# Inverse norms of the Fourier phase: from ten VectorE instructions a tile to one GpSimd power

## The chip, the cores and the metric

The program runs on all eight cores of one Trainium2 chip. Each core works on its own eighth of the batch and no core waits for another. The time is the device time of the slowest core in microseconds (us). Five engines run side by side on a core, each taking its own instructions strictly in the order written, and they wait for one another through semaphores: PE (TensorE), DVE (VectorE), ACT (ScalarE), POOL (GpSimd) and SP (SyncE, which here issues the DMAs).

## What is computed

Two decoder layers on x of 64 x 64 x 256, each with self-attention, cross-attention and a feed-forward part, with a layer norm behind each. The change lies in the self-attention of the second layer, which attends in the Fourier domain:

```python
q = (x @ W_q.T).reshape(B, S, H, hd)
kv = (x @ W_kv.T).reshape(B, S, H, hd)
qf = jnp.fft.fft(q, axis=-1)
kvf = jnp.fft.fft(kv, axis=-1)
qf = _l2_normalize_complex(qf)      # z / sqrt(sum(abs(z) ** 2))
kvf = _l2_normalize_complex(kvf)
kvf = jnp.cumsum(kvf, axis=1)
values_hat = jnp.fft.ifft(qf * kvf, axis=-1).real.astype(x.dtype)
return values_hat.reshape(B, S, D) @ W_o.T
```

H and hd are 16, so a row of x has 16 norms for q and 16 for kv: 32 columns for a tile of 128 rows.

## The kernel before, in words

A core has 512 rows of x, kept in `x_res` as four tiles of 128 rows by 256 columns, and each phase (ALIBI, WIDE, FFN, FOURIER, CROSS, EXPERTS with its ROUTING) goes over these four tiles. The phases overlap: while tile 0 is in FOURIER, tiles 2 and 3 are still in FFN, and tile 0 is in CROSS while tile 2 is in FOURIER. Next to this, ROUTING and EXPERTS need the expert weights as the sum of two float16 parts: `split_weights` loads 32 pieces through four staging buffers, ACT makes the high part (lines 578, 579) and POOL the low part (`w_lo`, line 584).

The order of the work on each engine is written out by hand in the table `DUE`: for every step of every phase a number for each tile, and `schedule` sorts an engine's steps by these numbers. The numbers set the order alone; what releases a step are its semaphores. A step stays in its place in its engine's row, so one that waits holds up all that is sorted behind it.

`fourier_attention` goes through these steps for a tile (u is the tile, buffers alternate by u % 2):

- PE `x_turned` (line 1298) transposes the tile, ACT copies it out (1343), PE `coefs` (1303) projects to 512 columns in PSUM, ACT `square` (1338) squares them.
- DVE `norms` (1359) sums the squares to 32 columns, `fa_norms`.
- DVE `invert` turns them into inverse square roots in `fa_inverse`: a guess on the integer bits (line 1371) and three Newton rounds of three instructions each (1375, 1377, 1380). Each of the ten waits for the one before it on the semaphore `fa_inv`. `DUE` holds 16 numbers for it, four for each tile, so that other steps can lie between the rounds.
- DVE `normed` (1396) multiplies the 512 columns by the inverses, PE `turned` (1315, 1318) transposes q and takes the running sum of kv, ACT copies q out (1351), DVE `products` (1388, 1389, 1390) multiplies, POOL `cross` (1284) adds two of the products, PE `projected` (1330) projects back, and DVE `sum` (1401) adds the residual and takes the statistics (273, 275).
- POOL `rstd` gets the layer norm's inverse deviation (lines 287 and 289; 289 is a power too, of one column), and DVE `apply` (296) writes the tile of `x_res`, which CROSS takes up (`quantise`, 858 to 868).

POOL has the same kind of steps of FFN and CROSS between these: `rstd` of FFN, whose result FFN's `apply` on DVE waits for (296 again, with the even buffers), `rows` (950, 1140), `round` (1135) and `shift` (935), which makes the scores of CROSS ready for the exponential. POOL has one more power, in ROUTING: line 1446 raises e to nine columns.

```python
def norm_rstd(k, pool, ph, u):
    ln, p = k.ln[ph % 2], u % 2
    pool.wait_ge(ln.moments, count(ph, u))
    pool.tensor_scalar(ln.rs[:, p, :], ln.mv[:, p, 1:2], EPS, None, ALU.add).then_inc(ln.eps, 1)
    pool.wait_ge(ln.eps, count(ph, u))
    pool.tensor_tensor(ln.rs[:, p, :], ln.rs[:, p, :], k.half[:, 0:1], ALU.pow).then_inc(ln.rstd, 1)
```

Of the kernel before, what the change touches and what calls it, by code (L numbers as in the profile page):

```python
# [19 lines left out]
P = 128  # L20
# [1238 lines left out]
def fourier_attention(k, ph):  # L1259
# [93 lines left out]
    def vector(e, part, t):  # L1353
        u, p = t, t % 2
        if part == "apply":
            norm_apply(k, e, ph, u, k.x[:, u, :])
        if part == "norms":
            e.wait_ge(s.squared, u + 1)
            e.tensor_reduce(n2[:, p].rearrange("p (s h) -> p s h", s=2),  # L1359
                            sq.rearrange("p (s r h) -> p s h r", s=2, h=H), X, ALU.add).then_inc(s.norm2, 1)  # L1360
        if part == "invert":


            u, step = divmod(t, 1 + NEWTON)
            p = u % 2
            y, product, at = inverse[:, p], newton[:, p], (1 + 3 * NEWTON) * u + 3 * step - 2
            if step == 0:
                e.wait_ge(s.norm2, u + 1)
                if past(u - 1):
                    e.wait_ge(s.normed, u - 1)  # L1370
                e.tensor_scalar(y.bitcast(I32), n2[:, p].bitcast(I32), -0.5, float(RSQRT_GUESS), ALU.mult,
                                ALU.add).then_inc(s.inv, 1)
            else:
                e.wait_ge(s.inv, at)
                e.tensor_tensor(product, y, y, ALU.mult).then_inc(s.inv, 1)  # L1375
                e.wait_ge(s.inv, at + 1)
                e.scalar_tensor_tensor(out=product, in0=product, scalar=-0.5, in1=n2[:, p], op0=ALU.mult,  # L1377
                                       op1=ALU.mult).then_inc(s.inv, 1)
                e.wait_ge(s.inv, at + 2)
                e.scalar_tensor_tensor(out=y, in0=product, scalar=1.5, in1=y, op0=ALU.add,  # L1380
                                       op1=ALU.mult).then_inc(s.inv, 1)
        if part == "products":
            e.wait_ge(s.qt_out, u + 1)
            if past(u - 1):
                e.wait_ge(s.y_done, u - 1)
            if past(u):
                e.wait_ge(s.p_sum, u)
            e.tensor_tensor(cr[:, 0, :], qt[:, 0, :], C[:, P:D], ALU.mult).then_inc(s.p_cross, 1)
            e.tensor_tensor(cr[:, 1, :], qt[:, 1, :], C[:, 0:P], ALU.mult).then_inc(s.p_cross, 1)
            e.tensor_tensor(pr[:, p, 0:2, :], qt, C.rearrange("p (c n) -> p c n", c=2), ALU.mult).then_inc(s.p_main, 1)  # L1390
        if part == "normed":
            e.wait_ge(s.inv, (1 + 3 * NEWTON) * (u + 1))
            if past(u - 1):
                e.wait_ge(s.cumulated, u - 1)
            inv = inverse[:, p].rearrange("p (s h) -> p s h", s=2).unsqueeze(2).broadcast_to([P, 2, 16, H])
            e.tensor_tensor(qk[:, p].rearrange("p (s r h) -> p s r h", s=2, h=H),
                            A[p].rearrange("p (s r h) -> p s r h", s=2, h=H), inv, ALU.mult).then_inc(s.normed, 1)
# [409 lines left out]
```

## Time and profile before

| What | Value |
|---|---|
| Median of three runs | 269.32 us (268.59 to 269.41) |
| Span of the profiled execution, slowest core (core 7) | 267.5 us |
| Spans of the eight cores | 265.7 to 267.5 us |
| PE busy | 214.7 us (80%) |
| DVE busy | 182.4 us (68%), 504 instructions |
| ACT busy | 135.0 us (50%) |
| POOL busy | 93.0 us (35%), 133 instructions |

The span runs from the first to the last instruction of the core. The profiled execution has no other time of its own on the page than this span; the median of the runs lies 1.8 us above it, which is what lies around the span. A share of busy time is a mean over stages that differ: FOURIER runs from about 112 to 168 us, and from 186 us on the experts fill PE. So the rows that count are those of single stages.

### The profile page before, as it was taken

To read this page: it belongs to the slowest core of one execution; us is meant where nothing else is said; L and a number is where in the kernel's file an instruction comes from. 1 tells how busy PE (TensorE), PEld (TensorE's weight loads), DVE (VectorE), ACT (ScalarE), POOL (GpSimd) and SP (SyncE) were. 2 spreads that over 40 slices of the span, in tenths; PEclk is the share of its full clock that TensorE was granted. 3 is DMA by queue.
4 is the path that set the end of the run, shared out by engine and by line. 5 is a ranking of instruction groups with operands and counts; after the bars stand their busy time and mean duration, and the time that the engine had idled before them with its cause. 6 is when DMAs were issued, how large, how long until landed. Compare 5 with 4: busy or idle time off the path is not lost.

```text
span 267.5 us, 4913 instructions; the slowest of 8 cores (265.7 to 267.5 us)
## 1 busy us (share of the span) xinstructions
PE 214.7 (80%) x1736; PEld 161.6 (60%) x1736; DVE 182.4 (68%) x504; ACT 135.0 (50%) x307; POOL 93.0 (35%) x133
## 2 busy tenths in 40 slices
PE   5568937379999978877496767879999999999992
PEld 5446826268877645445273555555777777777681
DVE  2237757826257977899899898798847775764542
ACT  2023405298677787747339733486384323422430
POOL 2340300644157368646257347352121320300101
PEclk9989995959999997999869998799999999999998
DMA  6999980130525104222221000000000000000000
GB/s 160 293 320 338 304 206 6 38 86 2 129 64 154 34 5 118 62 64 65 59 61 31 2 1 2 0 0 2 4 1 2 3 17 2 20 2 0 21 2 20
DMA packets 10583, 18.06 MB, mean 68 GB/s; under 512 B 3648, under 2 KB 9408, under 8 KB 10048
## 3 DMA queue, kind: packets, MB, share of 16 engines
q1 hardware_dynamic: 10560, 17.76, 23.2%
q8 instruction: 14, 0.23, 0.4%
q14 instruction: 9, 0.07, 0.1%
HBM read 17.23 MB, written 0.52 MB: 66 GB/s over the span
## 4 chain that ended last, share of the span: by engine, by line
PE 42%; DVE 29%; DMA 10%; issue 8%; POOL 3%; ACT 3%; SPq 3%; POOLq 0%; DVEq 0%; ACTq 0%
PE ps L1497 13%; DMA shared<-in_ffn 10%; PE ps L1524 8%; PE ps L1018 3%; DVE x_res L296 3%; PE ps L1509 3%; PE ps L1006 2%; PE ps L772 2%; DVE ffn_amax L463 2%; DVE fa_newton L1377 2%; DVE fa_norms L1359 2%; DVE h_scores L848 1%; PE ps L674 1%; DVE ln_odd_bn L273 1%; DVE fa_newton L1375 1%
## 5 line engine op out<-in xcount | busy, mean ns | idle before, releaser
L1497 PE MATMUL ps<-w_hi,shared 128*128 128x352 f16 x192 | 42.3, 314 | 1.2 <-DVE shared L1565 1.0
L584 POOL TENSOR_TENSOR w_lo<-w_staged,w_hi 128x400 f16<-128x400 f32 x32 | 31.1, 979 | 10.6 <-ACT w_staged L579 10.5
L1533 ACT ACTIVATE ex_silu<-ps 128x176 f32<-128x176 f32 x48 | 15.1, 318 | 32.9 <-PE ps L1497 32.7
L935 POOL TENSOR_TENSOR h_scores<-h_scores,h_row_max 128x512 f32<-128x512 f32 x16 | 17.1, 1073 | 39.0 <-DVE h_row_max L851 32.1
L1565 DVE SCALAR_TENSOR_TENSOR shared<-ex_silu,ex_coefs,ps 128x176 f32<-128x176 f32 x48 | 18.6, 393 | 13.0 <-ACT ex_silu L1533 12.9
L1524 PE MATMUL ps<-w_hi,shared 128*128 128x256 f16 (+1 forms) x136 | 25.1, 273 | 0.0
L287 POOL TENSOR_SCALAR ln_odd_rstd<-ln_odd_mv 128x1 f32<-128x1 f32 x12 | 2.6, 219 | 62.6 <-DVE ln_odd_mv L275 62.6
L1497 PEld LDWEIGHTS ps<-w_hi,shared 128*128 128x128 f16 x192 | 17.6, 98 | 10.8 <-issue 3.3
L1497 PE MATMUL ps<-w_lo,shared 128*128 128x352 f16 x96 | 22.1, 312 | 0.0
L578 ACT ACTIVATE w_hi<-w_staged 128x400 f16<-128x400 f32 x32 | 17.4, 543 | 6.3 <-DMA w_staged<-in_experts 6.2
L1577 DVE TENSOR_TENSOR shared<-ps,shared 128x512 f16<-128x512 f32 (+1 forms) x20 | 12.2, 608 | 10.6 <-ACT shared L1548 10.4
L1524 PE MATMUL ps<-w_lo,shared 128*128 128x256 f16 (+1 forms) x68 | 18.5, 272 | 0.0
L832 ACT ACTIVATE h_scores<-h_scores 128x512 f32<-128x512 f32 x16 | 9.9, 629 | 15.8 <-POOL h_scores L935 15.8
L579 ACT ACTIVATE w_staged<-w_staged 128x400 f32<-128x400 f32 x32 | 17.2, 538 | 0.0
L1548 ACT CAST shared<-ps 128x512 f16<-128x512 f32 (+1 forms) x20 | 10.4, 521 | 11.5 <-PE ps L1509 10.7
L1524 PEld LDWEIGHTS ps<-w_hi,shared 128*128 128x128 f16 (+1 forms) x136 | 13.3, 98 | 2.6 <-issue 0.8
L1497 PEld LDWEIGHTS ps<-w_lo,shared 128*128 128x128 f16 x96 | 9.4, 98 | 5.0
L756 PE MATMUL ps<-early,h_x_t 128*64 128x128 f32 x64 | 5.8, 331 | 8.1 <-ACT h_q_t L811 8.0
L819 ACT COPY h_probs_t<-ps 128x512 f32<-128x512 f32 x16 | 9.0, 597 | 5.6 <-PE ps L728 5.4
L674 PE MATMUL ps<-h_k_masked,h_q_t 64*64 64x256 f32 x128 | 11.4, 484 | 0.2 <-ACT h_q_t L811 0.2
L851 DVE TENSOR_REDUCE h_row_max<-h_scores 128x8 f32<-128x512 f32 x16 | 11.0, 686 | 0.6
L715 PEld LDWEIGHTS ps<-h_x_t,early 128*128 128x128 f32 x64 | 9.2, 225 | 3.5 <-issue 3.3
(214 smaller groups left out, 539.2 us busy)
## 6 DMA issues: line engine op xcount, KB each, us to landing
w_staged<-in_experts SPq DMA_DIRECT2D x32, 200.0 KB, 2.5
shared<-in_ffn SPq DMA_DIRECT2D x1, 2048.0 KB, 27.6
shared<-in_four SPq DMA_DIRECT2D x1, 1920.0 KB, 13.7
w_late<-in_late SPq DMA_DIRECT2D x1, 1487.0 KB, 17.8
w_c<-in_c SPq DMA_DIRECT2D x1, 1024.0 KB, 21.2
early<-in_a_qk SPq DMA_DIRECT2D x1, 512.0 KB, 5.6
h_x_t<-in_x_t SPq DMA_DIRECT2D x4, 128.0 KB, 8.9
early<-in_a_vo SPq DMA_DIRECT2D x1, 512.0 KB, 7.7
```

The costliest lines, as they stand in the source:

```text
L578: nc.scalar.activation(k.w_hi[:, i * EC:(i + 1) * EC], staged, ACT.Copy, scale=W_SCALE).then_inc(s_scaled, 1)
L579: nc.scalar.activation(staged, staged, ACT.Copy, scale=W_SCALE).then_inc(s_scaled, 1)
L584: e.tensor_tensor(k.w_lo[:, cols], we[:, i % STAGED, :], k.w_hi[:, cols], ALU.subtract).then_inc(k.w_lo_done, 1)
L674: m = e.matmul(S[64 * bt:64 * bt + 64, rg, c * D:(c + 1) * D], s.qt[rows, p, c, 64 * bt:64 * bt + 64], s.kt[rows, c, :, 64 * bt:64 * bt + ...
L851: e.tensor_reduce(s.mx[:, u % 2, heads], halves(u, half), X, ALU.max).then_inc(s.maxed, 1)
L935: e.tensor_tensor(halves(u, half), halves(u, half), largest, ALU.subtract).then_inc(s.shifted, 1)
L1497: m = e.matmul(GU[i % 2][:, 0:2 * FE], xt[:, u % 2, a, n, :], gu[c][:, n, unit, :], start=(a + c + n == 0), stop=(a == 1 and n == KC - 1))
L1524: m = e.matmul(Y, ht[0:rows, a, n, :], dn[c][0:rows, n, :], start=(n + a + c == 0), stop=(a == 1 and n == NH - 1))
L1533: nc.scalar.activation(act[:, i % 2], GU[i % 2][:, 0:FE], ACT.Silu, scale=LOGIT).then_inc(s.silu, 1)
L1548: nc.scalar.copy(ht[0:rows, 0, n0:n0 + nn, :], HT[0:rows, 0:nn * P].rearrange("p (n i) -> p n i", n=nn)).then_inc(s.ht_out, 1)
L1565: e.scalar_tensor_tensor(out=h[:, u % 2, unit * FE:(unit + 1) * FE], in0=act[:, i % 2], scalar=co[:, u % 2, min(unit, E8):min(unit, E8) + ...
L1577: e.tensor_tensor(ht[0:rows, 1, n0:n0 + nn, :], HT[0:rows, 0:nn * P].rearrange("p (n i) -> p n i", n=nn), ht[0:rows, 0, n0:n0 + nn, :], AL ...
```

## The change

The power replaces the guess and the Newton rounds. For a tile there is one instruction on POOL, `fa_norms` to the power of -0.5 into `fa_inverse`, with the exponents in the tile of 32 columns that held -0.5 before. Its place in POOL's row is set by the numbers at which the first instruction of each tile's `invert` stood on DVE. DVE's row loses the ten instructions and keeps the order of the others. `norms` gains a wait for the power of two tiles before, and `normed` waits for the power.

```diff
@@ DUE, "gpsimd"
         (FFN, "rstd"): (83.7, 92.7, 93.3, 105.8),
+        (FOURIER, "invert"): (92.4, 100.7, 109.4, 119.6),
         (FOURIER, "cross"): (100.3, 109.7, 121.5, 126.7),
@@ DUE, "vector"
         (FOURIER, "norms"): (90.7, 100.1, 106.5, 115.9),
-        (FOURIER, "invert"): (92.4, 92.5, 93.1, 94.1, 100.7, 101, 101.6, 102.3, 109.4, 109.8, 110.3, 111.7,
-            119.6, 120.1, 121.3, 122.5),
@@ fourier_attention, gpsimd
+        if part == "invert":
+
+            e.wait_ge(s.norm2, u + 1)
+            if past(u - 1):
+                e.wait_ge(s.normed, u - 1)
+            e.tensor_tensor(inverse[:, p], n2[:, p], k.half[:], ALU.pow).then_inc(s.inv, 1)
@@ fourier_attention, vector
         if part == "norms":
             e.wait_ge(s.squared, u + 1)
+            if past(u - 1):
+                e.wait_ge(s.inv, u - 1)
-        if part == "invert":
...
-            if step == 0:
...
-                e.tensor_scalar(y.bitcast(I32), n2[:, p].bitcast(I32), -0.5, float(RSQRT_GUESS), ALU.mult,
-                                ALU.add).then_inc(s.inv, 1)
-            else:
-                e.wait_ge(s.inv, at)
-                e.tensor_tensor(product, y, y, ALU.mult).then_inc(s.inv, 1)
-                e.wait_ge(s.inv, at + 1)
-                e.scalar_tensor_tensor(out=product, in0=product, scalar=-0.5, in1=n2[:, p], op0=ALU.mult,
-                                       op1=ALU.mult).then_inc(s.inv, 1)
-                e.wait_ge(s.inv, at + 2)
-                e.scalar_tensor_tensor(out=y, in0=product, scalar=1.5, in1=y, op0=ALU.add,
-                                       op1=ALU.mult).then_inc(s.inv, 1)
         if part == "normed":
-            e.wait_ge(s.inv, (1 + 3 * NEWTON) * (u + 1))
+            e.wait_ge(s.inv, u + 1)
```

The changed program's lines stand five lower than those of before in what both have ahead of the Fourier phase (287 becomes 282), and the power is its line 1280.

POOL's row where tile 0's power goes in, before. `ln_even_rstd` is FFN's inverse deviation, here of tile 1 and then of tile 2:

```order
L1140 TENSOR_TENSOR x_res<-x_res,w_late 128x256 [waits ff_rounded]
L584 TENSOR_TENSOR w_lo<-w_staged,w_hi 128x400 [waits sw_scaled]
L287 TENSOR_SCALAR ln_even_rstd<-ln_even_mv 128x1 [waits ln_even_moments]
L289 TENSOR_TENSOR ln_even_rstd<-ln_even_rstd,minus_half 128x1 [waits ln_even_eps]
L287 TENSOR_SCALAR ln_even_rstd<-ln_even_mv 128x1 [waits ln_even_moments]
L289 TENSOR_TENSOR ln_even_rstd<-ln_even_rstd,minus_half 128x1 [waits ln_even_eps]
L584 TENSOR_TENSOR w_lo<-w_staged,w_hi 128x400 [waits sw_scaled]
```

The same place in the changed program:

```order
L1135 TENSOR_TENSOR x_res<-x_res,w_late 128x256 [waits ff_rounded]
L579 TENSOR_TENSOR w_lo<-w_staged,w_hi 128x400 [waits sw_scaled]
L1280 TENSOR_TENSOR fa_inverse<-fa_norms,minus_half 128x32 [waits fa_norm2]
L282 TENSOR_SCALAR ln_even_rstd<-ln_even_mv 128x1 [waits ln_even_moments]
L284 TENSOR_TENSOR ln_even_rstd<-ln_even_rstd,minus_half 128x1 [waits ln_even_eps]
L282 TENSOR_SCALAR ln_even_rstd<-ln_even_mv 128x1 [waits ln_even_moments]
L284 TENSOR_TENSOR ln_even_rstd<-ln_even_rstd,minus_half 128x1 [waits ln_even_eps]
L579 TENSOR_TENSOR w_lo<-w_staged,w_hi 128x400 [waits sw_scaled]
```

The power now stands ahead of both of FFN's `rstd` pairs.

DVE's row behind `norms` of tile 0 in the changed program, where the ten instructions stood on both sides of the first `x_res` row:

```order
L1362 TENSOR_REDUCE fa_norms<-early 128x32 [waits fa_squared]
L1180 SCALAR_TENSOR_TENSOR ln_even_sum<-ps,ff_scales,x_res 128x256 [waits ff_h_out_scale,ln_even_x_ready,ff_bias_in,ff_y_done]
L268 BN_STATS ln_even_bn<-ln_even_sum 128x6 [waits ln_even_sum]
L270 BN_AGGR ln_even_mv<-ln_even_bn 128x2 [waits ln_even_stats]
L291 TENSOR_SCALAR x_res<-ln_even_sum,ln_even_mv,ln_even_rstd 128x256 [waits ln_even_rstd]
L1165 SCALAR_TENSOR_TENSOR h_scores<-ps,ff_scales,w_late 128x1024 [waits ff_h_turned,ff_out_scale,ff_hidden]
L1180 SCALAR_TENSOR_TENSOR ln_even_sum<-ps,ff_scales,x_res 128x256 [waits ff_h_out_scale,ln_even_x_ready,ff_bias_in,ff_y_done]
```

DVE's `x_res` row waits for `ln_even_rstd`, the pair that now stands behind the power on POOL.

POOL's row from tile 3's power on in the changed program (before, the row is the same without L1280, and its L1284 is here L1285):

```order
L930 TENSOR_TENSOR h_scores<-h_scores,h_row_max 128x512 [waits h_maxed] x2
L1280 TENSOR_TENSOR fa_inverse<-fa_norms,minus_half 128x32 [waits fa_normed,fa_norm2]
L579 TENSOR_TENSOR w_lo<-w_staged,w_hi 128x400 [waits sw_scaled]
L1285 TENSOR_TENSOR early<-early 128x128 [waits fa_y_done,fa_p_cross]
L282 TENSOR_SCALAR ln_odd_rstd<-ln_odd_mv 128x1 [waits ln_odd_moments]
L284 TENSOR_TENSOR ln_odd_rstd<-ln_odd_rstd,minus_half 128x1 [waits ln_odd_eps]
L579 TENSOR_TENSOR w_lo<-w_staged,w_hi 128x400 [waits sw_scaled]
```

Tile 3's power stands behind CROSS's two `shift` steps of tile 0 and ahead of tile 2's `cross` (L1285). Tile 2's power stands in the same way behind `rows` and right ahead of tile 1's `cross`; tile 1's power stands behind tile 0's `cross` and ahead of two `w_lo` and of FOURIER's `rstd` of tile 0.

## Rows read from the trace of the kernel before

**Rows 1.** Busy time by stage: length, then busy and count by engine, PE clock, DMA.

```profile
112.00:168.00 56.00, 39.23 (x294) 28.38 (x294) 50.75 (x135) 30.45 (x70) 29.40 (x44) 0.91 0.14 38
168.00:186.00 18.00, 14.61 (x149) 9.82 (x150) 15.42 (x57) 12.57 (x28) 7.74 (x9) 0.91 0.00 1
186.00:267.50 81.50, 75.71 (x614) 56.20 (x612) 49.15 (x157) 30.02 (x76) 11.81 (x18) 0.99 0.02 8
```

**Rows 2.** The chain that ended last: start, length (us), what.

```profile
136.41 0.87 DVE fa_newton L1377
...
185.86 2.08 PE ps L1497 x12
```

**Rows 3.** DVE's groups of `invert`: count, busy us, mean ns, idle before.

```profile
L1377 DVE SCALAR_TENSOR_TENSOR fa_newton<-fa_newton,fa_norms 128x32 f32<-128x32 f32 x12 | 4.4, 369 | 0.4
...
L1375 DVE TENSOR_TENSOR fa_newton<-fa_inverse 128x32 f32<-128x32 f32 x12 | 3.7, 311 | 0.2
...
L1380 DVE SCALAR_TENSOR_TENSOR fa_inverse<-fa_newton,fa_inverse 128x32 f32<-128x32 f32 x12 | 2.3, 192 | 0.4
L1371 DVE TENSOR_SCALAR fa_inverse<-fa_norms 128x32 int32<-128x32 int32 x4 | 1.9, 468 | 0.0
```

**Rows 4.** POOL's powers and `w_lo` by line: ns min/median/max, first and last start.

```profile
L1446 POOL TENSOR_TENSOR ex_router<-euler,ex_router x4: 1806/1806/1812, 172.5 to 230.2; 128x9 f32<-128x9 f32 x4
...
L289 POOL TENSOR_TENSOR ln_even_rstd<-ln_even_rstd,minus_half x12: 560/567/599, 56.1 to 218.1; 128x1 f32<-128x1 f32 x12
...
L584 POOL TENSOR_TENSOR w_lo<-w_staged,w_hi x32: 935/946/1383, 49.8 to 165.1; 128x400 f16<-128x400 f32 x32
```

**Rows 5.** POOL in order of time: start us, length us, line, operation.

```profile
114.92 0.27 POOL L287 TENSOR_SCALAR ln_even_rstd<-ln_even_mv 128x1 f32<-128x1 f32 x1
...
133.40 0.22 POOL L287 TENSOR_SCALAR ln_even_rstd<-ln_even_mv 128x1 f32<-128x1 f32 x1 [3.56 <-DVE ln_even_mv L275]
...
134.25 0.72 POOL L950 TENSOR_TENSOR x_res<-x_res,w_late 128x256 f32<-128x256 f32 x1
134.93 0.46 POOL L1284 TENSOR_TENSOR early<-early 128x128 f32<-128x128 f32 x1
...
146.72 1.04 POOL L935 TENSOR_TENSOR h_scores<-h_scores,h_row_max 128x512 f32<-128x512 f32 x1 [0.28 <-DVE h_row_max L851]
```

**Rows 6.** DVE in order of time, 112 to 153 us.

```profile
116.15 0.41 DVE L296 TENSOR_SCALAR x_res<-ln_even_sum,ln_even_mv,ln_even_rstd 128x256 f32<-128x256 f32 x1
...
118.24 0.47 DVE L1185 SCALAR_TENSOR_TENSOR ln_even_sum<-ps,ff_scales,x_res 128x256 f32<-128x256 f32 x1
...
122.44 1.03 DVE L1359 TENSOR_REDUCE fa_norms<-early 128x32 f32<-128x512 f32 x1
...
128.97 1.02 DVE L296 TENSOR_SCALAR x_res<-ln_odd_sum,ln_odd_mv,ln_odd_rstd 128x256 f32<-128x256 f32 x1 [0.42 <-POOL ln_odd_rstd L289]
...
131.23 1.01 DVE L1359 TENSOR_REDUCE fa_norms<-early 128x32 f32<-128x512 f32 x1
...
139.31 0.42 DVE L1401 TENSOR_TENSOR ln_odd_sum<-ps,x_res 128x256 f32<-128x256 f32 x1
...
142.96 1.05 DVE L1359 TENSOR_REDUCE fa_norms<-early 128x32 f32<-128x512 f32 x1
...
152.23 0.41 DVE L1401 TENSOR_TENSOR ln_odd_sum<-ps,x_res 128x256 f32<-128x256 f32 x1
```

**Rows 7.** PE in order of time: FFN's last product, and `projected` twice.

```profile
116.95 1.04 PE L1231 MATMUL ps<-w2q,diag 128*128 128x256 bf16 x8
...
136.54 2.64 PE L1330 MATMUL ps<-f_out,early 128*128 128x256 f32 x6
...
149.98 1.53 PE L1330 MATMUL ps<-f_out,early 128*128 128x256 f32 x6 [0.97 <-DVE early L1390]
```

**Rows 8.** Busy time by stage, as in rows 1: a gap of PE and after.

```profile
128.00:131.40 3.40, 0.00 (x0) 0.00 (x0) 2.74 (x7) 0.00 (x0) 1.70 (x3) 1.00 0.14 25
131.40:139.10 7.70, 6.97 (x29) 5.98 (x30) 7.42 (x19) 2.96 (x8) 3.74 (x6) 0.56 0.21 61
```

More of the change, by code:

```diff
@@ L9 @@
 F32 = mybir.dt.float32
-I32 = mybir.dt.int32
 F16 = mybir.dt.float16
@@ L37 @@
 Q_SCALE = HD ** -0.5
-RSQRT_GUESS, NEWTON = 0x5F3759DF, 3
 GW, EW = KC * NU * 2 * FE, KC * NU * 2 * FE + NH * D
@@ L1266, in fourier_attention @@
                                    "qt_out", "cumulated", "p_main", "p_cross", "p_sum", "y_done"))
-    n2, inverse, newton = sb("fa_norms", [P, 2, 2 * H]), sb("fa_inverse", [P, 2, 2 * H]), sb("fa_newton", [P, 2, 2 * H])
+    n2, inverse = sb("fa_norms", [P, 2, 2 * H]), sb("fa_inverse", [P, 2, 2 * H])
     room = fields(k.early, {"x_t": D, "q_t": D, "coefs": 4 * D, "products": 6 * P, "cross": 2 * P, "squares": 2 * D})
@@ L1358, in vector @@
             e.wait_ge(s.squared, u + 1)
+            if past(u - 1):
+                e.wait_ge(s.inv, u - 1)
             e.tensor_reduce(n2[:, p].rearrange("p (s h) -> p s h", s=2),
                             sq.rearrange("p (s r h) -> p s h r", s=2, h=H), X, ALU.add).then_inc(s.norm2, 1)
-        if part == "invert":
-            u, step = divmod(t, 1 + NEWTON)
-            p = u % 2
-            y, product, at = inverse[:, p], newton[:, p], (1 + 3 * NEWTON) * u + 3 * step - 2
-            if step == 0:
-                e.wait_ge(s.norm2, u + 1)
-                if past(u - 1):
-                    e.wait_ge(s.normed, u - 1)
-                e.tensor_scalar(y.bitcast(I32), n2[:, p].bitcast(I32), -0.5, float(RSQRT_GUESS), ALU.mult,
-                                ALU.add).then_inc(s.inv, 1)
-            else:
-                e.wait_ge(s.inv, at)
-                e.tensor_tensor(product, y, y, ALU.mult).then_inc(s.inv, 1)
-                e.wait_ge(s.inv, at + 1)
-                e.scalar_tensor_tensor(out=product, in0=product, scalar=-0.5, in1=n2[:, p], op0=ALU.mult,
-                                       op1=ALU.mult).then_inc(s.inv, 1)
-                e.wait_ge(s.inv, at + 2)
-                e.scalar_tensor_tensor(out=y, in0=product, scalar=1.5, in1=y, op0=ALU.add,
-                                       op1=ALU.mult).then_inc(s.inv, 1)
         if part == "products":
```

## The prediction

> **What bounds the kernel now.** Read the stages first, by busy time [rows 1]. From 112 to 168 us, the stretch with the Fourier phase, DVE is busy 50.75 of 56 us and PE 39.23; from 186 us on PE has 75.71 of 81.5. So DVE sets the pace of the first stretch, PE that of the experts, and the experts can't start before the tiles come out of the first. The chain of waits says the same [rows 2]: it runs over DVE, through the Newton rounds themselves (L1377 at 136.41), and from 185.86 over PE. Each engine takes its row in order, so a delay of DVE in the first stretch is handed on whole, unless something behind it had time to spare. POOL, busy 29.40 of the 56 us, looks free. That is a share; what counts is what stands in POOL's row behind a new, long instruction.
>
> **What goes.** Ten instructions a tile on DVE: the four groups of the guess and the rounds sum to 4.4 + 3.7 + 2.3 + 1.9 = 12.3 us over four tiles [rows 3]. If the powers cost nothing that anyone waits for, that is the most that could come back.
>
> **What a power of 32 columns costs.** The trace of before has no such instruction, but two powers of the same form on POOL: one column takes 0.567 us and nine take 1.806, the nine with no spread [rows 4]. That is (1.806 - 0.567) / 8 = 0.155 us a column, so 32 columns take P = 0.567 + 31 x 0.155 = **5.37 us**. The ends: never less than nine columns take, 1.81 us; and at most the mean price of a column in the row of nine, 32 x 0.201 = 6.42 us. I take 5.37, as two rows at different widths fix both the start and the slope, and the nine columns speak for a loop over columns.
>
> The rule that says otherwise: the Trainium skill, "GPSIMD Engine Reference", section 3.1, gives a two-input elementwise instruction on GpSimd about 2.6 cycles an element at 1.2 GHz. By it, 31 more columns would add only some 0.07 us to the one-column power, an estimate from that page, and the change would come out as in the first rival. The row of nine columns speaks against it: 1.24 us more for eight columns.
>
> **Where the powers stand, tile by tile.** I follow DVE's row and let each step wait for what it needs. A delay is counted at the next row that is sure to wait.
>
> *Tile 0.* The power takes the place where POOL started FFN's `rstd` pair, 114.92 [rows 5]. That pair needs 0.85 us (133.40 to 134.25, start to start [rows 5]). It now ends at 114.92 + 5.37 + 0.85 = 121.14, and DVE's x_res, which started at 116.15 [rows 6], starts some 0.05 later, at 121.19: 5.0 late. Behind it PE transposes this tile and does FFN's last product, which ended at 116.95 + 1.04 = 117.99 [rows 7], 1.84 after x_res started; FFN's sum (118.24 [rows 6]) then starts at 121.19 + 1.84 + 0.05 = 123.08: **4.8 late**. That DVE has lost its three last Newton steps there doesn't help, as it waits for PE.
>
> *Tile 1.* Before, from `norms` to the Fourier phase's first x_res were 128.97 - 122.44 = 6.53 us [rows 6]. Now: `norms` 1.03, the power 5.37, the two w_lo that stand behind it on POOL, 2 x 0.95 [rows 4], the `rstd` pair 0.85, hand-overs 0.1: 9.25. **2.7 more.** The power would end before DVE needs it for long; it is the w_lo and `rstd` behind it that x_res waits for.
>
> *Tile 2.* Before, from `norms` (131.23) to the sum of tile 1 (139.31) were 8.08 us [rows 6]. Now FFN's `rstd` starts 133.40 - 131.23 = 2.17 after `norms`, as before, and `rows` follow; tile 1's `cross` started 134.93 - 131.23 = 3.70 after it [rows 5], and the power now stands right ahead of it: 3.70 + 5.37 + 0.45 for `cross`, then PE's `projected` and 0.13 to the sum. With the 2.64 us that `projected` took there [rows 7] that is 12.29, **4.2 more**; with 1.53 it is 11.18, 3.1 more.
>
> *Tile 3.* Before, from `norms` (142.96) to the sum of tile 2 (152.23) were 9.27 us [rows 6]. Now the second `shift` starts 146.72 - 142.96 = 3.76 after `norms` and takes 1.04 [rows 5], then the power, a w_lo of 0.95, `cross` 0.45, `projected` and 0.13: 3.76 + 1.04 + 5.37 + 0.95 + 0.45 + 0.13 = 11.70, with 1.53 for `projected` 13.2 (3.9 more) and with 2.64 14.3 (**5.0 more**).
>
> **PE's clock.** `projected` took 2.64 us in one place and 1.53 in another [rows 7]. The first followed a gap of PE from 128 to 131.4 us, behind which the granted clock was 0.56 for 7.7 us [rows 8], near the lower of its two levels, 1.2 of 2.4 GHz. In the changed kernel PE stands still for over 3.4 us ahead of each of these places (it has no work but what waits for POOL), so I take the slow price, and double FFN's product of 1.04 us at tile 0 as well: 5.8.
>
> **The sum.** 5.8 + 2.7 + 4.2 + 5.0 = 17.7 us; with the clock full everywhere 4.8 + 2.7 + 3.1 + 3.9 = 14.5. The sum is made against the profiled execution, with a span of 267.5 us; the median of the runs lies 1.8 us above, and I take that as unchanged: 269.3 + 17.7 = **287.0 us**. Behind tile 2's sum, tile 3's products wait for the normed tile, which waits for the same power, so both are late alike; from there the row of DVE is as before, and I count no gain and no loss. Nothing else is moved: DVE's other steps keep their order, the w_lo come later by the same delay as the experts that read them, and the DMAs behind them are 200 KB each, with the buses almost idle (0.14 of their time, [rows 1]).
>
> **The rivals.**
>
> *The power is cheap and DVE is relieved: faster.* At the streaming price P is about 0.57 + 31 x 0.002 = 0.63 us, where 0.002 us a column comes from POOL's plain two-input instructions: 0.95 us at 400 columns [rows 4] and 0.46 at 128 [rows 5]. By the same walk tile 0 gives 4.8 - 4.74 = 0.1, tile 1 -2.0, tile 2 between 0 (PE's other work stands ahead of `projected`) and -1.6, tile 3 -0.8: -2.7 to -4.3, so 265.0 to 266.6, near 266. It decides at the P where the walk with the full clock gives nothing: 5.37 - 14.5 / 4 = 1.7 us, below what nine columns take. For it speaks only that DVE is the bound [rows 1]; against it, rows 4. Chance 0.06.
>
> *The power is cheaper by the column when there are many.* Between 1.81 and about 4 us: at 1.81 the sum falls by 4 x 3.56 = 14.2 us, to 3.5 or less, about 273; at 4 us to some 281. For it speaks that a loop may do columns in blocks and that nine is an odd number of them; against it nothing but the straight line through two points. Chance 0.11.
>
> *The delay is partly taken back later.* From 168 to 186 us PE has 18 - 14.6 = 3.4 us free and from 186 on 81.5 - 75.7 = 5.8 [rows 1]. Were all of it used, 287.0 - 9.2 = 278. Against it: the order is fixed, and PE's gaps are waits for the same chain. Chance 0.09.
>
> *Nothing that can be measured*, within 0.3% or 0.8 us, about what a measurement of this kernel can tell from no change: a P near 1.7 us. Chance 0.03. That the change does not do what it says is out: the rows of the order show the four powers on POOL and none of the ten on DVE.
>
> **How the numbers follow.** The forecast, 282 to 292 us with P from 5 to 6.4 us and the clock either way, has 0.71: 287.0. The end at 6.42 us gives 287.0 + 4 x 1.05 = 291.2. Faster 0.06 and same 0.03 are the cases above; the rest, 0.91, is slower. The range leaves out those two and the lower half of the cheaper power: 276 to 292.
>
> **What would show it.** Right: four powers on POOL of 5.2 to 5.6 us each; DVE idle for some 5 us behind tile 0's `norms`, with FFN's `rstd` named as what ended it; and idle again ahead of `normed` or the sums of each later tile, up to some 20 us in all where it had nearly none; the first experts on PE some 17 us later, and the stretch behind them as long as before. Wrong in the price: powers of another length, with the delays of the walk falling by four times the difference. Wrong in the walk: powers of 5.4 us and a delay of under 10 us, which would mean that the waits I put on the path were covered. Wrong altogether: DVE without gaps and less busy from 112 to 168 us.

## The result and the profile after

The changed kernel took **287.81 us** (median of four runs, 287.36 to 288.91), against 269.22 us (268.59 to 269.41) for the kernel before in the same comparison: a ratio of 1.0704, with a 95% interval of 1.0678 to 1.0731. It is 18.6 us slower. The forecast was 287.0 us, or 17.7 us more. In the profiled execution the slowest core (core 5) has a span of 286.0 us, the eight cores 282.7 to 286.0, their median 283.9; before they had 265.7 to 267.5, with a median of 266.3. Some runs of these kernels fall into a slower state, in which the cores of one die show a lower clock; every median, ratio and middle core below is of the other runs alone.

Three rows of the page of the changed kernel: the busy times, the chain that ended last by engine, and the group of the new instruction (count, then busy us and mean ns of one, then idle time ahead of it). Lines stand five lower than before where nothing else was edited above them, and some 18 lower behind the Fourier phase.

```profile
PE 218.8 (76%) x1736; PEld 165.1 (58%) x1736; DVE 171.9 (60%) x464; ACT 135.0 (47%) x307; POOL 114.5 (40%) x137
...
PE 48%; DVE 16%; POOL 10%; issue 10%; DMA 9%; ACT 3%; SPq 3%; POOLq 0%; DVEq 0%; ACTq 0%
...
L1280 POOL TENSOR_TENSOR fa_inverse<-fa_norms,minus_half 128x32 f32<-128x32 f32 x4 | 21.8, 5446 | 0.5 <-DVE fa_norms L1362 0.5
```

The four powers are there, at 5.45 us each, and POOL has 21.5 us more to do than the 93.0 us of before. DVE lost its forty instructions (504 to 464) and 10.5 us of work. The same row of the page of before:

```profile
PE 42%; DVE 29%; DMA 10%; issue 8%; POOL 3%; ACT 3%; SPq 3%; POOLq 0%; DVEq 0%; ACTq 0%
```

So DVE left the chain to a large part (29 to 16%), and PE (42 to 48%) and POOL (3 to 10%) came in.

The stages, in the columns of [rows 1]. The last one is 81.5 us long, as the last of [rows 1] is, and ends with the span:

```profile
112.00:168.00 56.00, 28.63 (x150) 19.50 (x150) 26.96 (x59) 24.55 (x56) 41.99 (x35) 0.80 0.14 37
168.00:186.00 18.00, 13.53 (x141) 11.10 (x142) 12.98 (x35) 5.54 (x13) 8.56 (x14) 0.86 0.01 1
...
204.50:286.00 81.50, 75.81 (x614) 56.24 (x614) 49.42 (x159) 29.95 (x76) 11.82 (x18) 1.00 0.02 8
```

From 112 to 168 us DVE is busy 26.96 us where it had 50.75 of 56, PE 28.63 for 39.23, and only POOL has more, 41.99 for 29.40. (The stretch is fixed in time, so with everything later it also holds less of the work.) The first matmul of the experts starts at 190.87 us where it started at 172.69. The stage of the experts holds the same 614 matmuls and 75.81 us of PE, where it had 75.71: it is shifted, not stretched. So 18.2 of the span's 18.5 us are lost ahead of the experts, in the stretch of the Fourier phase, in which no engine is now the bound; they wait in turn.

What POOL does in that stretch, in order of time (start, length, operation):

```profile
114.65 5.46 POOL L1280 TENSOR_TENSOR fa_inverse<-fa_norms,minus_half 128x32 f32<-128x32 f32 x1
120.19 0.22 POOL L282 TENSOR_SCALAR ln_even_rstd<-ln_even_mv 128x1 f32<-128x1 f32 x1
...
129.52 5.44 POOL L1280 TENSOR_TENSOR fa_inverse<-fa_norms,minus_half 128x32 f32<-128x32 f32 x1 [0.47 <-DVE fa_norms L1362]
134.94 1.84 POOL L579 TENSOR_TENSOR w_lo<-w_staged,w_hi 128x400 f16<-128x400 f32 x2
136.86 0.22 POOL L282 TENSOR_SCALAR ln_odd_rstd<-ln_odd_mv 128x1 f32<-128x1 f32 x1
...
143.74 5.44 POOL L1280 TENSOR_TENSOR fa_inverse<-fa_norms,minus_half 128x32 f32<-128x32 f32 x1
149.15 0.45 POOL L1285 TENSOR_TENSOR early<-early 128x128 f32<-128x128 f32 x1
...
154.67 0.94 POOL L579 TENSOR_TENSOR w_lo<-w_staged,w_hi 128x400 f16<-128x400 f32 x1
...
161.67 5.45 POOL L1280 TENSOR_TENSOR fa_inverse<-fa_norms,minus_half 128x32 f32<-128x32 f32 x1
167.09 0.94 POOL L579 TENSOR_TENSOR w_lo<-w_staged,w_hi 128x400 f16<-128x400 f32 x1
167.99 0.45 POOL L1285 TENSOR_TENSOR early<-early 128x128 f32<-128x128 f32 x1
```

Behind each power stands what another engine waits for: FFN's `rstd` at 120.19 us, the `rstd` at 136.86 behind two `w_lo`, `cross` (L1285) at 149.15 and 167.99. DVE's row shows who waited (in square brackets the idle time ahead of the instruction, and what ended it):

```profile
121.11 0.41 DVE L291 TENSOR_SCALAR x_res<-ln_even_sum,ln_even_mv,ln_even_rstd 128x256 f32<-128x256 f32 x1 [6.79 <-POOL ln_even_rstd L284]
...
128.40 1.04 DVE L1362 TENSOR_REDUCE fa_norms<-early 128x32 f32<-128x512 f32 x1
...
135.00 0.69 DVE L1378 TENSOR_TENSOR early<-ps,fa_inverse 128x512 f32<-128x512 f32 x1 [3.13 <-POOL fa_inverse L1280]
137.77 1.02 DVE L291 TENSOR_SCALAR x_res<-ln_odd_sum,ln_odd_mv,ln_odd_rstd 128x256 f32<-128x256 f32 x1 [2.08 <-POOL ln_odd_rstd L284]
...
140.04 1.01 DVE L1362 TENSOR_REDUCE fa_norms<-early 128x32 f32<-128x512 f32 x1
...
143.80 0.41 DVE L291 TENSOR_SCALAR x_res<-ln_even_sum,ln_even_mv,ln_even_rstd 128x256 f32<-128x256 f32 x1
...
152.64 0.42 DVE L1383 TENSOR_TENSOR ln_odd_sum<-ps,x_res 128x256 f32<-128x256 f32 x1 [6.18 <-PE ps L1331]
...
154.74 1.03 DVE L291 TENSOR_SCALAR x_res<-ln_odd_sum,ln_odd_mv,ln_odd_rstd 128x256 f32<-128x256 f32 x1 [0.41 <-POOL ln_odd_rstd L284]
...
156.91 1.05 DVE L1362 TENSOR_REDUCE fa_norms<-early 128x32 f32<-128x512 f32 x1
...
167.15 0.69 DVE L1378 TENSOR_TENSOR early<-ps,fa_inverse 128x512 f32<-128x512 f32 x1 [3.93 <-POOL fa_inverse L1280]
171.48 0.42 DVE L1383 TENSOR_TENSOR ln_odd_sum<-ps,x_res 128x256 f32<-128x256 f32 x1 [3.64 <-PE ps L1331]
```

Only two of the six long waits name the power; the others name what was queued behind it, on POOL or, through `cross`, on PE. The two waits for PE (L1331, `projected`) must be followed one step further, as PE was itself waiting. In PE's row, FFN's last product behind tile 0's power (it belongs to FFN's tile 2), and then `projected` of tiles 1, 2 and 3:

```profile
122.12 1.91 PE L1226 MATMUL ps<-w2q,diag 128*128 128x256 bf16 x8
...
149.70 2.90 PE L1331 MATMUL ps<-f_out,early 128*128 128x256 f32 x6 [3.61 <-issue]
...
168.54 2.90 PE L1331 MATMUL ps<-f_out,early 128*128 128x256 f32 x6 [5.67 <-issue]
...
178.76 1.46 PE L1331 MATMUL ps<-f_out,early 128*128 128x256 f32 x6
```

PE stood still for 3.61 and 5.67 us ahead of the two middle `projected`, until `cross` had come, and then took 2.90 us for what takes 1.46 in the last row. The first product took 1.91 us, where [rows 7] have 1.04.

### The profile page after: what moved, and what is told of

Same layout as the page of the kernel before. It is cut to its first block, busy times and chain, and to the rows that moved or that the text cites. A ratio compares the mean times of both kernels' runs of the same rounds, so it can differ in the third digit from the quotient of the medians.

```text
span 286.0 us, 4879 instructions; the slowest of 8 cores (282.7 to 286.0 us)
## 1 busy us (share of the span) xinstructions
PE 218.8 (76%) x1736; PEld 165.1 (58%) x1736; DVE 171.9 (60%) x464; ACT 135.0 (47%) x307; POOL 114.5 (40%) x137
## 4 chain that ended last, share of the span: by engine, by line
PE 48%; DVE 16%; POOL 10%; issue 10%; DMA 9%; ACT 3%; SPq 3%; POOLq 0%; DVEq 0%; ACTq 0%
PE ps L1479 14%; DMA shared<-in_ffn 9%; PE ps L1506 7%; POOL fa_inverse L1280 4%; PE ps L1491 3%; PE ps L1013 2%; POOL w_lo L579 2%; PE ps L1331 2%; PE ps L1001 2%; DVE x_res L291 2%; PE ps L767 2%; DVE ffn_amax L458 2%; DVE h_scores L843 1%; POOL h_scores L930 1%; PE ps L710 1%
## 5 line engine op out<-in xcount | busy, mean ns | idle before, releaser
L1479 PE MATMUL ps<-w_hi,shared 128*128 128x352 f16 x192 | 42.9, 317 | 0.8 <-DVE shared L1547 0.7
L1547 DVE SCALAR_TENSOR_TENSOR shared<-ex_silu,ex_coefs,ps 128x176 f32<-128x176 f32 x48 | 18.5, 393 | 12.9 <-ACT ex_silu L1515 12.6
L1479 PEld LDWEIGHTS ps<-w_hi,shared 128*128 128x128 f16 x192 | 17.7, 99 | 10.8 <-issue 3.1
L1280 POOL TENSOR_TENSOR fa_inverse<-fa_norms,minus_half 128x32 f32<-128x32 f32 x4 | 21.8, 5446 | 0.5 <-DVE fa_norms L1362 0.5
L1506 PE MATMUL ps<-w_lo,shared 128*128 128x256 f16 (+1 forms) x68 | 18.5, 272 | 0.0
L1331 PE MATMUL ps<-f_out,early 128*128 128x256 f32 x24 | 8.8, 521 | 9.3 <-issue 9.3
L1530 ACT CAST shared<-ps 128x512 f16<-128x512 f32 (+1 forms) x20 | 10.4, 519 | 11.5 <-PE ps L1491 10.7
L1331 PEld LDWEIGHTS ps<-f_out,early 128*128 128x128 f32 x24 | 5.8, 259 | 10.8 <-issue 9.9
L723 PE MATMUL ps<-w_a_small,h_scores 128*128 128x128 f32 x64 | 9.8, 286 | 2.5 <-ACT h_scores L827 1.9
```

The lines of the kernel that those rows point to most:

```text
L1280: e.tensor_tensor(inverse[:, p], n2[:, p], k.half[:], ALU.pow).then_inc(s.inv, 1)
L1331: m = e.matmul(Y, pr[:, p, c, :], k.f_out[:, c, :], start=(c == 0), stop=(c == 2))
L1479: m = e.matmul(GU[i % 2][:, 0:2 * FE], xt[:, u % 2, a, n, :], gu[c][:, n, unit, :], start=(a + c + n == 0), stop=(a == 1 and n == KC - 1))
L1506: m = e.matmul(Y, ht[0:rows, a, n, :], dn[c][0:rows, n, :], start=(n + a + c == 0), stop=(a == 1 and n == NH - 1))
L1530: nc.scalar.copy(ht[0:rows, 0, n0:n0 + nn, :], HT[0:rows, 0:nn * P].rearrange("p (n i) -> p n i", n=nn)).then_inc(s.ht_out, 1)
L1547: e.scalar_tensor_tensor(out=h[:, u % 2, unit * FE:(unit + 1) * FE], in0=act[:, i % 2], scalar=co[:, u % 2, min(unit, E8):min(unit, E8) + ...
```

## Experiments

All experiments ran on eight cores; each is compared with runs of the kernel before on the same chip. Diffs are against the changed kernel, except where the text says otherwise. "Middle core" is the median of the eight spans of a run, and of these values over the runs: 265.6 us before, in each of the comparisons of this section, and 284.0 for the change, 18.4 more.

### What does a power cost by the column?

Three kernels shorten the power and leave its place, its waits and all that reads it.

One column:

```diff
-            e.tensor_tensor(inverse[:, p], n2[:, p], k.half[:], ALU.pow).then_inc(s.inv, 1)
+            e.tensor_tensor(inverse[:, p, 0:1], n2[:, p, 0:1], k.half[:, 0:1], ALU.pow).then_inc(s.inv, 1)
...
-            inv = inverse[:, p].rearrange("p (s h) -> p s h", s=2).unsqueeze(2).broadcast_to([P, 2, 16, H])
+            inv = inverse[:, p, 0:1].unsqueeze(2).unsqueeze(3).broadcast_to([P, 2, 16, H])
```

> The changed kernel with a power of one column a tile in place of 32, and this one inverse used for all heads of q and kv (the other norms are left out). Theory (the price of the columns, put on the chain through POOL's row, is the whole loss): the power falls to 0.57 us, every wait behind it goes, and DVE keeps the relief: 265 to 267 us, as the walk gave for a cheap power (-2.7 to -4.3). Rival (the place on POOL costs whatever the length, as a hand-over to a busy engine): still above 272 us. Other rival (all of DVE's 12.3 us come back): about 257 us.

Sixteen columns, with `0:H` in the power and in what `normed` reads:

> The changed kernel with a power of 16 columns a tile, the inverses of q used for kv as well (the norms of kv are left out). Theory (a price by the column): 16 columns take 1.81 + 7 x 0.158 = 2.91 us, 2.53 us less than 32, four times on the chain: 287.8 - 10.1 = 277.7 us, down to 274.5 if PE's clock recovers in the shorter gaps. Rival (a price by the instruction, or columns in blocks of 32): a power of over 4.5 us and a time of over 284 us.

Eight columns, with `0:8` in the same places:

> The changed kernel with a power of eight columns a tile, used for all heads of q and kv (the other norms are left out). By the straight line through one, 16 and 32 columns (0.552, 2.914, 5.440 us) the power takes 0.552 + 7 x 0.158 = 1.66 us, about the 1.7 us at which the walk gave neither a gain nor a loss. Theory: within 1.5 us of the kernel before, 267.7 to 270.7 us. Rival (the loss is not linear in the length, a first part of it is free): under 267 us; other rival (POOL's row is full at any length): over 272 us.

| Columns | One power, us | Median, us | Ratio to before (95% interval) | Middle core, us |
|---|---|---|---|---|
| 1 | 0.552 | 267.68 | 0.9928 (0.9888 to 0.9967) | 263.2 |
| 8 | 1.658 | 270.75 | 1.0083 (1.0054 to 1.0112) | 266.7 |
| 16 | 2.914 | 277.89 | 1.0327 (1.0245 to 1.0409) | 274.5 |
| 32 (the change) | 5.44 | 287.81 | 1.0704 (1.0678 to 1.0731) | 284.0 |

The price is a straight line: (1.658 - 0.552) / 7 = 0.158 us a column, (2.914 - 1.658) / 8 = 0.157, (5.44 - 2.914) / 16 = 0.158. That settles the two rivals on the price: the power is neither cheap nor cheaper by the column when there are many. The rule weighed in the prediction (the Trainium skill, "GPSIMD Engine Reference", section 3.1, about 2.6 cycles an element) is not what this operation follows; the traces have 0.158 us for a column where that figure would give some 0.002, an estimate from that section of the Trainium skill.

Without its price the change is worth little. With one column DVE has all of its relief, and the middle core gains 2.4 us of the 12.3 us of removed work; the ratio is 0.7% lower, and the 267.68 us lie above the 265 to 267 that were expected. DVE then waits for others: on the slowest core of that run the longest of its waits in this stretch are 3.04 us for PE (`projected`) and 1.90 us for POOL (FFN's `rstd`).

Sixteen columns (two runs only) came out as expected (277.7), eight just above what was expected (267.7 to 270.7). Eight columns are already dearer than the Newton rounds, by 2.2 us in the ratio and 1.1 in the middle core. A straight line between one column and eight crosses zero in the middle core at 0.55 + 1.11 x 2.4 / 3.5 = 1.3 us: the point from which a power costs time lies near there, and not at the 1.7 us of the prediction. By its walk at the full clock eight columns would cost 14.5 - 4 x (5.37 - 1.66) = -0.3 us; which wait makes up the difference was not followed.

From eight columns to sixteen the middle core loses 7.8 us, though the four powers grow by 4 x 1.256 = 5.0 us only. The rest shows in PE's row. `projected` of tile 2 on core 0, with eight columns and with sixteen:

```profile
148.68 1.53 PE L1331 MATMUL ps<-f_out,early 128*128 128x256 f32 x6 [0.47 <-issue]
```

```profile
157.50 2.90 PE L1331 MATMUL ps<-f_out,early 128*128 128x256 f32 x6 [2.29 <-issue]
```

Over the eight cores, `projected` of tiles 1 and 2 took 1.53 us in 11 of 16 places with eight columns and 2.90 in 14 of 16 with sixteen. Twice 1.37 us are 2.7, about as much as the powers leave open; no run tested that apart.

### Is it the result of the power that comes late, or what stands behind it?

The kernel before, with its Newton rounds, and the same four powers in POOL's row, written to a tile that nothing reads (diff against the kernel before):

```diff
         (FFN, "rstd"): (83.7, 92.7, 93.3, 105.8),
+        (FOURIER, "power"): (92.4, 100.7, 109.4, 119.6),
         (FOURIER, "cross"): (100.3, 109.7, 121.5, 126.7),
...
+        if part == "power":
+            e.wait_ge(s.norm2, u + 1)
+            e.tensor_tensor(unused[:, p], n2[:, p], k.half[:], ALU.pow).then_inc(s_power, 1)
...
             e.wait_ge(s.squared, u + 1)
+            if past(u - 1):
+                e.wait_ge(s_power, u - 1)
```

> The kernel before, guess and Newton rounds on DVE and all, with the same four powers at the same places of POOL's row, written to a tile that nothing reads. Nothing waits for the inverse from POOL here; DVE keeps its ten instructions a tile. Theory (what is held up is what stands behind the power in POOL's row: FFN's rstd, the Fourier phase's rstd behind two w_lo, cross twice): 286 to 289 us, as the changed kernel. Rival (the loss is DVE's wait for the inverse itself ahead of normed): 269 to 272 us.

It took 287.82 us, a ratio of 1.0696 (1.0669 to 1.0723), with a middle core of 284.5: the changed kernel's time, though no instruction reads the powers. Its DVE row, and in it `normed` of tile 3 (L1403):

```profile
120.94 0.41 DVE L297 TENSOR_SCALAR x_res<-ln_even_sum,ln_even_mv,ln_even_rstd 128x256 f32<-128x256 f32 x1 [5.01 <-POOL ln_even_rstd L290]
...
152.35 0.42 DVE L1408 TENSOR_TENSOR ln_odd_sum<-ps,x_res 128x256 f32<-128x256 f32 x1 [5.65 <-PE ps L1335]
...
164.45 0.69 DVE L1403 TENSOR_TENSOR early<-ps,fa_inverse 128x512 f32<-128x512 f32 x1
...
171.18 0.42 DVE L1408 TENSOR_TENSOR ln_odd_sum<-ps,x_res 128x256 f32<-128x256 f32 x1 [6.04 <-PE ps L1335]
```

`normed` runs at 164.45 us, while the power of its tile ends at 161.38 + 5.44 = 166.82. Yet the sum of tile 2 comes at 171.18, within 0.3 us of the changed kernel's 171.48. The loss is the length of the powers in POOL's row, for what is queued behind them; and the Newton rounds, back in DVE's row, cost nothing beside it that shows.

### How much of it is the place?

The changed kernel with the four powers and five `w_lo` sorted otherwise on POOL: tile 0's power behind FFN's first `rstd`, the `w_lo` behind the `rstd`, and the powers of tiles 2 and 3 behind `cross`, as tile 1's was already.

```diff
-        (FOURIER, "invert"): (92.4, 100.7, 109.4, 119.6),
+        (FOURIER, "invert"): (92.8, 100.4, 109.8, 121.6),
...
-            79.6, 80.4, 84.4, 88.5, 90.4, 91.9, 97.8, 100.7, 101.5, 104.8, 110.1, 110.9, 114.2, 116.7, 120.7,
+            79.6, 80.4, 84.4, 88.5, 90.4, 91.9, 97.8, 103.6, 103.7, 104.8, 111.7, 111.8, 114.2, 116.7, 122,
```

> The changed kernel with POOL's row in another order: tile 0's power behind FFN's first rstd pair, tile 1's and tile 2's powers with the w_lo behind the Fourier phase's rstd pair, tile 2's and tile 3's powers behind cross. Powers as long as before. Theory (place times price): the waits of cross and rstd behind the power go, what stays is normed's own wait for the power: +1.8, +0.9, +0.9 and +2.1 over the four tiles, and some 0.6 for a blocked x_res: 275.5 us, between 274 and 277.5. Rival (the length alone counts, a power of 5.44 us is on the path at any place): over 284 us. Other rival (with the right order the relief of DVE shows): under 269 us.

It took 277.09 us (276.06 to 278.09), a ratio of 1.0297 (1.0259 to 1.0335), within what was expected. So 10.7 of the 18.6 us hung on the place. Now `normed` waits for each of the four powers; from the list of waits (us in total, times, longest):

```profile
DVE early L1378 <- POOL fa_inverse L1280: 7.3, 4, 3.1
```

The four waits of `normed`, 2.37, 1.35, 0.54 and 3.06 us, add up to 7.3 us, close to the remaining 7.9. That they are the whole of it is not shown, as the sums wait for `projected` too and DVE is relieved of the rounds. In these two orders the parts trade: with the power earlier, others wait behind it; with it later, its own reader does.

### One power alone

Tile 0 alone by a power, with the guess and the rounds kept for the others (diff cut to its core; against the changed kernel):

```diff
+RSQRT_GUESS, NEWTON = 0x5F3759DF, 3
+POWERED, ROUNDS = (0,), (1, 2, 3)
...
-        (FOURIER, "invert"): (92.4, 100.7, 109.4, 119.6),
+        (FOURIER, "power"): (92.4,),
...
+        (FOURIER, "invert"): (100.7, 101, 101.6, 102.3, 109.4, 109.8, 110.3, 111.7, 119.6, 120.1, 121.3, 122.5),
```

> The change for tile 0 alone; tiles 1 to 3 keep the guess and the Newton rounds on DVE. Theory (each tile's delay is handed on whole to the end): 269.2 + 5.8 to 6.0 = 275.1 us, between 274.3 and 275.8. Rival (later stages have time to spare and take part of it back): under 273 us.

Tile 3 alone, the same with `POWERED, ROUNDS = (3,), (0, 1, 2)`:

> The change for tile 3 alone, tiles 0 to 2 as before. Theory: the sum of tile 2 comes 5.0 to 5.3 us later, behind the power, a w_lo, cross and a slow projected: 269.2 + 5.3 = 274.5 us, or 273.2 if PE's clock is full again for tile 3's own projected, as it was in the changed kernel (1.46 us in place of 2.77). Rival (taken back later): under 272 us.

Tile 3 alone took 274.2 us, a ratio of 1.018 (1.0151 to 1.0208), between the two figures expected; its middle core lost 4.6 us. Its `projected` of tiles 2 and 3 are those of the changed kernel, the first slow behind a gap and the second fast:

```profile
155.42 2.90 PE L1338 MATMUL ps<-f_out,early 128*128 128x256 f32 x6 [4.21 <-issue]
...
166.06 1.46 PE L1338 MATMUL ps<-f_out,early 128*128 128x256 f32 x6
```

Tile 0 alone took 278.31 us, a ratio of 1.034 (1.0318 to 1.0363): 9.3 us, where 275.1 us, 6 more than before, were expected. The middle core, at 271.7 us, lost 6.1, about the term of the sum (5.8). But in the profiled execution six of the eight cores ended at 269.4 to 272.7 us and two, core 1 and core 6, at 276.9 and 276.8; in each of the other three runs one core ended at 276.1 to 276.5 and the rest by 273.7. Two of its stages (columns as in [rows 1]) on core 1, and `projected` of tile 2 there:

```profile
142.00:155.00 13.00, 10.06 (x61) 6.75 (x60) 11.83 (x28) 9.57 (x23) 6.59 (x9) 0.76 0.16 47
155.00:172.00 17.00, 14.29 (x112) 11.93 (x112) 14.36 (x38) 7.38 (x18) 6.97 (x10) 0.73 0.00 1
```

```profile
158.15 2.69 PE L1338 MATMUL ps<-f_out,early 128*128 128x256 f32 x6
```

and the same on core 5:

```profile
142.00:155.00 13.00, 8.99 (x67) 5.82 (x65) 12.04 (x32) 11.25 (x27) 6.81 (x9) 0.98 0.08 23
155.00:172.00 17.00, 12.08 (x140) 9.53 (x140) 14.35 (x39) 8.33 (x21) 8.94 (x14) 0.90 0.01 2
```

```profile
152.99 1.53 PE L1338 MATMUL ps<-f_out,early 128*128 128x256 f32 x6 [0.98 <-DVE early L1401]
```

Both cores run the same program and both had a low mean clock just before (0.78 and 0.74 from 130 to 142 us). Core 5 had 0.98 from 142 to 155 us, core 1 had 0.76 there and 1.00 only from 190 on, and came out 7.5 us later. But 3.1 of these 7.5 us are older than the power: core 1 started tile 0's `norms` at 112.54 us, core 5 at 109.41. The cleaner comparison is core 2, which started it at 112.28 and came out at 272.7 us, 4.2 before core 1. Its two stages, and its `projected` of tile 2:

```profile
142.00:155.00 13.00, 9.02 (x64) 6.53 (x63) 12.01 (x31) 10.52 (x25) 7.50 (x10) 0.89 0.18 49
155.00:172.00 17.00, 12.10 (x124) 9.62 (x124) 15.53 (x44) 7.39 (x18) 8.25 (x13) 0.96 0.00 1
```

```profile
156.20 1.47 PE L1338 MATMUL ps<-f_out,early 128*128 128x256 f32 x6
```

The time of the kernel is that of the slowest of eight cores. So two things meet on core 1: it came late into the phase, and its PE stayed slow for longer, which goes with some 4 us against core 2. That the clock is the cause of these 4 us is argued from the rows; no run held it fixed. What was missed here was missed on the slowest core, not in the middle.

### How much of the loss is PE's clock?

Matmuls whose results nobody reads, put into PE's row ahead of `projected` of tiles 1 and 2, where it stands still. At first 8 and 14 of them:

```diff
-            e.wait_ge(s.p_sum, u + 1)
-
             if past(u):
                 e.wait_ge(ln.sum, count(ph, u - 1))
+            for _ in range((0, 8, 14, 0)[u]):
+                e.matmul(Y, pr[:, p, 0, :], k.f_out[:, 0, :], start=True, stop=True)
+            e.wait_ge(s.p_sum, u + 1)
```

> The changed kernel, in which PE repeats the first product of projected into its own, still free, place in PSUM while it waits for cross: 8 times for tile 1, 14 times for tile 2. Nothing else is changed, and the last of them should end before cross does. Theory (the slow clock behind PE's gaps is part of the loss): projected of tiles 1 and 2 takes 1.5 us in place of 2.9, and the time falls by up to 2.8: 285 us, between 284.7 and 286.5. Rival (the clock there costs nothing, as something else ends at the same time): 287.8 us.

288.77 us, a ratio of 1.0733 (1.0704 to 1.0762), where 284.7 to 286.5 were expected. `projected` fell to 1.56 and 1.46 us, but on the slowest core the 14 ran from 162.74 to 169.36 us, past the time at which `projected` could have started, and `projected` of tile 3 went from 1.46 to 2.58 us. The edit added about what it saved: inconclusive. So with 5 and 8, `range((0, 5, 8, 0)[u])`:

> As the run before with PE kept busy, but with 5 repeats for tile 1 and 8 for tile 2, as the 8 and 14 there ended up to 2 us after cross. Theory (the slow clock ahead of projected is a part of the loss): projected of tiles 1 and 2 takes 1.5 us in place of 2.9, and the middle one of the eight cores' spans falls by some 2 us below the changed kernel's 283.9. Rival (the clock's slow stretches come back at other places, which undoes it): spans within 1 us of 283.9 in the middle, with PE's clock no higher from 150 to 205 us.

286.04 us, a ratio of 1.0634 (1.0614 to 1.0655), 0.7% under the changed kernel, with 282.4 us in the middle core, 1.6 less. The rows of `projected` of tiles 1, 2 and 3 on its slowest core, with the added matmuls (L1329) ahead of them:

```profile
145.33 3.71 PE L1329 MATMUL ps<-f_out,early 128*128 128x256 f32 x10
149.10 1.56 PE L1332 MATMUL ps<-f_out,early 128*128 128x256 f32 x6
...
162.21 5.10 PE L1329 MATMUL ps<-f_out,early 128*128 128x256 f32 x16
167.15 1.46 PE L1332 MATMUL ps<-f_out,early 128*128 128x256 f32 x6
176.35 2.70 PE L1332 MATMUL ps<-f_out,early 128*128 128x256 f32 x6
```

Twice some 1.4 us were saved, and 1.2 given back: `projected` of tile 3 takes 2.54 to 2.70 us on six cores, where it took 1.46 to 2.33 before this edit. The slow clock is thus a part of the loss: 2.8 us in these two places, of which 1.6 were left as a gain in the middle core, as the slow clock came back at the next `projected`.

### Two Newton rounds in place of three

If DVE's relief is worth some 2.4 us and the power more than eats it up, a relief can be had without POOL. The kernel before with two Newton rounds instead of three, which gives up the last round's accuracy (diff against it, without the numbers of its steps in `DUE`):

```diff
-RSQRT_GUESS, NEWTON = 0x5F3759DF, 3
+RSQRT_GUESS, NEWTON = 0x5F3759DF, 2
```

> The kernel before with two Newton rounds in place of three: 12 instructions fewer on DVE (2.3 to 3.4 us of its busy time), POOL untouched. It leaves out the last round's accuracy. Theory (DVE sets the pace in this stretch, but PE's work stands close behind at tiles 0 and 2): the round's 0.6 us come back at tiles 1 and 3 and 0.1 to 0.2 at the others: 269.2 - 1.4 = 267.8 us, between 267.2 and 268.6. Rival (DVE is not the bound): 269.2 us. Other rival (all of it comes back): 266.5 us or less.

267.63 us, a ratio of 0.9943 (0.9917 to 0.9969), as expected, and 263.4 us in the middle core, 2.2 less. So it is faster than both kernels, by 0.6% against the one before. That is nearly all that one column in place of the whole of `invert` gave (2.4); what fewer rounds still would give was not run.

## Why the prediction came out

The place and the mechanism were right in the main, and the sum was 0.9 us too low (its terms unrounded make 17.8). That it came so close owes something to luck: at the sum of tile 2 it was 1.55 us short, and 0.75 us that it had not counted came back later. Its steps, against rows of the changed kernel:

| Step | Predicted, us | Measured, us |
|---|---|---|
| One power of 32 columns | 5.37 | 5.44 |
| Tile 0: FFN's x_res starts | 121.19 | 121.11 |
| Tile 0: delay as far as the next `norms` (128.40; 122.44 in [rows 6]) | 5.8 | 5.96 |
| Tile 1: `norms` to x_res (128.40 to 137.77) | 9.25 (+2.7) | 9.37 (+2.8) |
| Tile 2: `norms` to the sum of tile 1 (140.04 to 152.64) | 12.29 (+4.2) | 12.60 (+4.5) |
| From that sum to tile 3's `norms` (152.64 to 156.91; 139.31 to 142.96 before) | 3.65 (0) | 4.27 (+0.6) |
| Tile 3: `norms` to the sum of tile 2 (156.91 to 171.48) | 14.3 (+5.0) | 14.57 (+5.3) |
| Sum at that point (171.48; 152.23 before) | +17.7 | +19.25 |
| From there to the end of the span | 0 | -0.75 |
| Span (286.0; 267.5 before) | +17.7 | +18.5 |

Three terms were mis-sized or left out.

**`projected` at the slow clock.** Taken as 2.64 us from [rows 7], it took 2.90 in both places. The 2.64 were not all at the lower level: [rows 8] have a mean of 0.56 there, and 2.90 is nearly twice the 1.46 of the fast one. That is 0.26 us in each of tiles 2 and 3.

**The x_res beside a `w_lo`.** Between the sum of tile 1 and tile 3's `norms` nothing was expected to change. But x_res took 1.03 us instead of 0.41, since POOL's `w_lo` was put beside it: `w_lo` from 154.67 to 155.61 us, x_res from 154.74 to 155.77, its end 0.16 us behind the other's. Tile 1's x_res ends as closely behind its `w_lo` (138.79 and 138.65). On all eight cores these two x_res took 1.02 or 1.03 us. This was to be seen before the change, in the x_res of 1.02 us at 128.97 of [rows 6]. The Trainium skill says in "GPSIMD Engine Reference", section 1, that GpSimd shares its interfaces to SBUF with VectorE, and that some forms of VectorE's instructions contend with it there; the rows agree for `w_lo`. For the power they show none: x_res at 143.80 us took 0.41 while a power ran from 143.74 to 149.18, and its like took 0.41 on each of the other cores.

**What was given back.** The step "from there the row of DVE is as before, and I count no gain and no loss" failed by 0.75 us, in the kernel's favour: `projected` of tile 3 took 1.46 us for 2.77 before, so that tile's sum is 180.70 - 162.38 = 18.3 us late and not 19.25. Why the clock was up there is not shown: PE stood still for 1.83 us shortly ahead of it, and for 2.14 before the change, and on the eight cores it took from 1.46 to 2.33 us.

Of the signs that were named: the powers of 5.2 to 5.6 us, the wait of some 5 us for FFN's `rstd` (6.79, since the rounds that filled its start are gone), the first experts some 17 us later (18.2) and the stage behind as long as before are all there. The idle time of DVE was put too low: not some 20 us from 112 to 168 but 56 - 26.96 = 29 us. The removed work left holes as well: with one column, where no wait is over 3.04 us, DVE is idle for 56 - 40.70 = 15.3 us of this stretch, and 5.3 before the change.

Of the rivals, the cheap power and the one cheaper in bulk fell with the price; a delay taken back later came to 0.75 us and not 9.2, through a faster `projected` and not through PE's gaps. Of the gain that the change seemed to offer, 12.3 us of DVE's work, little was there to be had: one column for 32 gives 2.4 us in the middle core.

Not settled is how the 18.6 us divide between POOL's row and PE's clock. The step from eight columns to sixteen and the added matmuls both put some 2.7 us on the two slow `projected`, but the added matmuls brought a slow place back, and no run held PE at the full clock throughout.

## What to carry to other kernels

Before an operation is moved to an engine with a low busy share, take its price at two widths from rows of the same operation, and then list what stands behind it in that engine's row and who waits for that: here an operation whose result nobody read cost as much as the whole change. A part can be won back by sorting (10.7 of 18.6 us here), but a long instruction must stand somewhere, and in both orders run here either its reader waited or its followers did. Where a stage is limited by a chain over several engines, the work that leaves the busiest of them is worth only what the next wait leaves over; a short version of the removed part (one round less, or one column) measures that before anything is rewritten.

## What the runs showed of the hardware

- A power on GpSimd costs 0.158 us a column of 128 partitions, on a base of some 0.4 us, from 1 to 32 columns, with hardly any spread (5.440 to 5.455 us).
- While it runs, VectorE's x_res is not held up: it took 0.41 us beside a power, but 1.02 to 1.03 us beside a `w_lo`, on all eight cores.
- Eight cores with the same program differ in PE's clock over the same stretch: 0.73, 0.90 and 0.96 from 155 to 172 us on cores 1, 5 and 2 with tile 0 alone. With tile 0 alone the spans lay 6.2 to 7.5 us apart in all four runs, in 17 runs of the kernel before beside it 1.9 to 4.8. Its time was 3.2 us over what was expected, its middle core within 0.3 us of the walk's term.
- So the losses of single tiles do not add up on the slowest core: tile 0 alone cost 9.3 us and tile 3 alone 5.2, together 14.5 of 18.6, while the two other powers are worth 7 us by the walk. In the middle core the two cost 6.1 and 4.6, and with those 7 us they make 17.7 of 18.4.
